# Four half chunks begun on the first two row blocks, idle transposes in the first waits, a third place for x, chunk 3 by halves

### What does this kernel compute?

```python
deg = jnp.maximum((adj != 0).astype(jnp.float32).sum(-1), 1.0)
h = jnp.maximum(_layernorm(x), 0.0)
x = x + _L0_gnn_ref(h, adj, wr, wd, b0)     # leaky_relu(A_norm @ [h_top @ wr ; h_bottom @ wd] + b0), A = adj + I
h = jnp.maximum(_layernorm(x), 0.0)
x = x + _L1_gnn_ref(h, adj, W1, b1)         # (a_norm @ h) @ W1.T + b1
h = jnp.maximum(_layernorm(x), 0.0)
x = x + _L2_gnn_ref(h, adj, W2, b2)         # tanh((A_norm @ h) @ W2.T + b2), A = adj + I
h = jnp.maximum(_layernorm(x), 0.0)
x = x + _L3_gnn_ref(h, adj, deg, W3, b3)    # relu((a_norm @ h + h) @ W3 + b3), a_hat = adj + I
```

### What was edited?

The units are cut and ordered anew, and the first burst may hold eight steps and several units:

```diff
+FIRST_BURST = 8
-PARKED = ((7, 0, 0, 2), (7, 1, 0, 4), (6, 1, 0, 4), (6, 0, 0, 6), (5, 1, 0, 6), (5, 0, 0, 6), (4, 1, 0, 6), (4, 0, 0, 6))
-UNITS = PARKED + ((7, 0, 2, 12), (7, 1, 4, 14), (6, 1, 4, 16), (6, 0, 6, 18), (5, 1, 6, 18), (5, 0, 6, 18),
-                  (4, 1, 6, 18), (4, 0, 6, 18), (3, 0, 0, 18), (3, 1, 0, 18))
+PARKED = ((7, 0, 0, 2), (7, 1, 0, 2), (6, 1, 0, 2), (6, 0, 0, 2), (5, 1, 0, 4), (5, 0, 0, 4), (4, 1, 0, 6), (4, 0, 0, 6))
+UNITS = PARKED + ((7, 0, 2, 8), (7, 1, 2, 8), (6, 1, 2, 8), (6, 0, 2, 12), (5, 1, 4, 14), (5, 0, 4, 16),
+                  (7, 0, 8, 18), (7, 1, 8, 18), (6, 1, 8, 18), (4, 1, 6, 18), (4, 0, 6, 18), (3, 0, 0, 18), (3, 1, 0, 18))
...
-        while len(steps) < BURST and u < len(UNITS) and at < min(UNITS[u][3], there):
+        most = FIRST_BURST if j == 1 else BURST
+        while len(steps) < most and u < len(UNITS) and at < min(UNITS[u][3], there):
             steps.append((u, at))
             at += 1
-        if u < len(UNITS) and at == UNITS[u][3]:
-            u += 1
-            at = UNITS[u][2] if u < len(UNITS) else 0
+            if at == UNITS[u][3]:
+                u += 1
+                at = UNITS[u][2] if u < len(UNITS) else 0
+
+                if j % 2 and j > 1:
+                    break
```

```diff
+                if UNITS[u][3] < first_left[ch, c]:
+                    dve.wait_ge(partial_copied, parked_as[ch, c] + 1)
+                    at = parking(parked_as[ch, c])
+                    V.tensor_tensor(at, partial_bank[:, :], at, ALU.add).then_inc(partial_copied, 1)
+                    return
...
-                for u in ended_in[2 * i - 1] if i > 0 else []:
+                for u in ended_in[2 * i - 1] if i > 1 else ended_in[1] if i == 0 else []:
                     take_partial(u)
```

Transposes whose result nobody reads stand in TensorE's first three waits:

```diff
+WAITS = (18, 8, 18)
...
+            def keep_turning(times):
+
+                for _ in range(times):
+                    nc.tensor.transpose(bank[0][:, 0:P], ident[:, :], ident[:, :])
+
             pe.wait_ge(ident_made, 1)
+            keep_turning(WAITS[0])
             transpose_h(0)
+            keep_turning(WAITS[1])
             pe.wait_ge(wmax_part_made, 1)
...
+            keep_turning(WAITS[2])
             pe.wait_ge(w_in_made, 1)
             input_product(0)
```

In layer 0 the chunks' x now rotate through three places, so that a load no longer waits for the store of the chunk two before it:

```diff
+        x_third = slots[:, 0:2].rearrange("p s k c -> p (s k) c")
+        def x_of(layer, i, s):
+
+            n = 2 * i + s
+            if layer == 0 and 2 <= n <= 5:
+                return (x_third, x[:, 0], x[:, 1], x_third)[n - 2]
+            return x[:, s]
...
+            sp.wait_ge(hT_done, T // 2)
+            sp.wait_ge(partial_copied, len(UNITS) - 2)
+            sp.dma_start(x_third, rows_of(x_in, 2)).then_inc(x_in_sb[0], 16)
...
+            def load_x_input(n):
+
+                sp.wait_ge(x_stored[(n - 3) % 2], 16 * ((n - 3) // 2 + 1))
+                sp.wait_ge(g_made, n - 2)
+                sp.wait_ge(x_in_sb[n % 2], 16 * (n // 2))
+                sp.dma_start(x_of(0, n // 2, n % 2), rows_of(x_in, n)).then_inc(x_in_sb[n % 2], 16)
...
-                    if i < NC - 1:
-                        load_x(0, i + 1, s)
+                    if 2 * i + s + 3 < NCH:
+                        load_x_input(2 * i + s + 3)
```

Chunk 3 is finished one half of the channels after the other, with the wait for `pooled_unit_made` before its second half:

```diff
+            pe.wait_ge(partial_copied, len(UNITS))
+            for c in range(KT):
+                first = first_left[STREAMED, c]
+                if c == 1:
+                    pe.wait_ge(pooled_unit_made, 2)
+                for j in range(first, T):
+                    done = pool_half(acc(STREAMED)[c], STREAMED, c, j, j == first, j == T - 1)
+                    if (c, j) in ((0, 22), (1, 26)):
+                        untranspose(1 + c)
+            done.then_inc(acc_done, 1)
```

More of the change, by code:

```diff
@@ L113, in build @@
         parked_as = {(ch, c): u for u, (ch, c, _, _) in enumerate(PARKED)}
-        stored = [u for u in range(len(PARKED), len(UNITS)) if UNITS[u][0] > STREAMED]
+        stored = [u for u, (ch, c, _, n) in enumerate(UNITS) if n == first_left[ch, c] and ch > STREAMED]
         partial_dram = nc.dram_tensor("partial_sums", (len(stored), P, CHUNK), F32, kind="Internal").ap()
@@ L418, in store_x @@
                 sp.wait_ge(x_made, layer * NCH + 2 * i + s + 1)
-                sp.dma_start(rows_of(x_dram if layer < 3 else out, ch), x[:, s]).then_inc(x_stored[s], 16)
+                sp.dma_start(rows_of(x_dram if layer < 3 else out, ch), x_of(layer, i, s)).then_inc(x_stored[s], 16)
             def load_x(layer, i, s):
@@ L426, in load_x @@
                     sp.wait_ge(g_made, 2 * (before - 1) + s + 1)
-                sp.dma_start(x[:, s], rows_of(x_in if layer == 0 else x_dram, ch)).then_inc(x_in_sb[s], 16)
+                sp.dma_start(x[:, s], rows_of(x_dram, ch)).then_inc(x_in_sb[s], 16)
+            def load_x_input(n):
[3 more added lines that the diff above has]
+                sp.dma_start(x_of(0, n // 2, n % 2), rows_of(x_in, n)).then_inc(x_in_sb[n % 2], 16)
             def load_block(i, which, src, k):
@@ L770, in _ @@
             nc.tensor.matmul(maxes_all[:, :], power[0:4, :], maxes_diag[0:4, :], start=True, stop=True).then_inc(maxes_made, 1)
-            untransposed_behind = {(3, 20): 1, (3, 30): 2}
+            pe.wait_ge(partial_copied, len(UNITS))
[8 more added lines that the diff above has]
+            done.then_inc(acc_done, 1)
+            untransposed_behind = {}
             for ch in range(STREAMED + 1, NCH):
@@ L774, in _ @@
                 untransposed_behind[ch, min(first + (14 if ch == 5 else 10), T - 1)] = ch - 1
[L776 to L783, removed]
+            for ch in range(STREAMED + 1, NCH - 1):
+                pe.wait_ge(pooled_made, 4)
+                if ch > 4:
+                    pe.wait_ge(pooled_added, {5: 2, 6: 4}[ch])
                 for j in range(T):
@@ L968, in normalize @@
                 b, s = n // 2, n % 2
+                xs = x_of(n // NCH, n % NCH // 2, s)
                 act.wait_ge(ln_made, n + 1)
@@ L976, in normalize @@
                 for q in range(CT):
-                    last = nc.scalar.activation((g_low if s else g_top)[:, q, :], x[:, s, q, :], ACT.Relu,
+                    last = nc.scalar.activation((g_low if s else g_top)[:, q, :], xs[:, q, :], ACT.Relu,
                                                 bias=ln_bias[:, q:q + 1], scale=ln_scale[:, q:q + 1])
@@ L1069, in _ @@
                     act.wait_ge(partial_copied, len(UNITS))
+                    act.wait_ge(x_stored[1], 16 * NC)
                     for l in range(3):
@@ L1163, in take_partial @@
                 if first > 0:
-                    dve.wait_ge(partial_copied, parked_as[ch, c] + 1)
+                    before = max(v for v in range(u) if UNITS[v][:2] == (ch, c))
+                    dve.wait_ge(partial_copied, before + 1)
                     V.tensor_tensor(to, partial_bank[:, :], parking(parked_as[ch, c]), ALU.add).then_inc(partial_copied, 1)
@@ L1286, in add_update @@
                 layer, i, s = n // NCH, n % NCH // 2, n % 2
-                xs = x[:, s]
+                xs = x_of(layer, i, s)
                 if layer in (0, 2):
```

### What did one profiled run look like?

The page is one execution under the profiler, slowest core; times in us unless marked ns, Lnnn a source line. Parts: engine busy times, 40 slices in busy tenths (PEclk is TensorE's granted clock), DMA queues, the critical chain, the costliest instruction groups (busy, mean ns, idle before and its releaser), DMA issues.

```text
span 938.4 us, 11794 instructions
## 1 busy us (share of the span) xinstructions
PE 909.8 (97%) x4614; PEld 454.1 (48%) x4614; DVE 518.8 (55%) x1102; ACT 327.5 (35%) x455; POOL 146.2 (16%) x179
## 2 busy tenths in 40 slices
PE   4899999999999999999999999999999999999997
PEld 2455455545444454545545454554545454554544
DVE  4554444447898867684746346374645652333416
ACT  5767777743443322130312215133333410010101
POOL 2112222242233001010111021222210100000000
PEclk9999999999999999999999999999999999999999
DMA  9999999967775865634362376566465198666421
GB/s 370 393 370 372 382 384 382 398 208 285 275 254 201 286 238 210 258 135 179 127 235 110 103 301 206 179 226 219 166 235 161 43 340 312 180 211 192 160 110 45
DMA packets 83366, 221.48 MB, mean 236 GB/s; under 512 B 21360, under 2 KB 60784, under 8 KB 62832
## 3 DMA queue, kind: packets, MB, share of 16 engines
q1 hardware_dynamic: 73616, 183.52, 54.9%
q0 software_dynamic: 5888, 33.56, 9.2%
q10 hardware_dynamic: 3808, 3.67, 1.2%
HBM read 159.91 MB, written 56.62 MB: 231 GB/s over the span
## 4 chain that ended last, share of the span: by engine, by line
PE 70%; DMA 16%; DVE 5%; ACT 4%; issue 2%; POOL 1%; SPq 0%; ACTq 0%; DVEq 0%
PE bank L864 57%; DMA arena<-in_adj 13%; PE bank L814 6%; PE bank L699 5%; ACT field L928 3%; DMA field<-s_slabs 2%; DMA x_between_layers<-arena 1%; DVE stats L1097 1%; DVE arena L1280 1%; DVE arena L1296 1%; DVE field L1330 0%; DMA arena<-in_x 0%; ACT arena L977 0%; DVE arena L1351 0%; PE bank L692 0%
## 5 line engine op out<-in xcount | busy, mean ns | idle before, releaser
L864 PE MATMUL bank<-field 128*128 128x512 fp8e4 x2688 | 585.1, 379 | 3.2 <-DVE field L1206 2.2
L864 PEld LDWEIGHTS bank<-field 128*128 128x128 f16 x2688 | 262.5, 98 | 316.5 <-DVE field L1206 3.2
L699 PE MATMUL bank<-field 128*128 128x512 fp8e4 x1024 | 230.9, 383 | 1.7 <-DVE field L1144 1.1
L699 PEld LDWEIGHTS bank<-field 128*128 128x128 f16 x1024 | 100.9, 99 | 117.6 <-issue 5.4
L928 ACT ACTIVATE field<-arena,tiny 128x2048 fp8e4<-128x2048 f32 x64 | 128.1, 2002 | 49.9 <-DMA arena<-in_adj 49.9
L1383 DVE TENSOR_TENSOR arena<-bank,arena 128x512 f32<-128x512 f32 x48 | 32.9, 690 | 156.0 <-PE bank L864 108.6
L1031 ACT ACTIVATE arena<-arena,pooled_unit 128x512 f16<-128x512 f32 x47 | 32.6, 718 | 171.2 <-DVE arena L1383 107.6
L1023 ACT COPY arena<-bank 128x512 f32<-128x512 f32 x36 | 20.4, 582 | 187.3 <-PE bank L864 187.2
L977 ACT ACTIVATE arena<-arena,ln_bias,ln_scale 128x256 f32<-128x256 f32 x96 | 49.7, 588 | 71.0 <-DVE ln_bias L1308 71.0
L1388 DVE SCALAR_TENSOR_TENSOR arena<-arena,pooled_unit 128x512 f16<-128x512 f32 x47 | 34.2, 748 | 64.9 <-ACT arena L1031 64.9
L814 PE MATMUL bank<-slots,arena 128*128 128x256 f16 x576 | 67.0, 273 | 0.7 <-DVE arena L1498 0.7
(11 more groups left out here) (110 smaller groups left out, 544.6 us busy)
## 6 DMA issues: line engine op xcount, KB each, us to landing
arena<-in_adj SPq DMA_DIRECT2D x64, 1024.0 KB, 7.0
field<-s_slabs SPq DMA_DIRECT2D x60, 1024.0 KB, 5.1
s_slabs<-field POOLq DMA_DIRECT2D x24, 1024.0 KB, 5.1
x_between_layers<-arena SPq DMA_DIRECT2D x24, 512.0 KB, 3.3
arena<-x_between_layers SPq DMA_DIRECT2D x24, 512.0 KB, 5.4
arena<-in_x SPq DMA_DIRECT2D x8, 512.0 KB, 4.8
s_slabs<-field SPq DMA_DIRECT2D x4, 1024.0 KB, 5.0
raw_blocks<-field SPq DMA_DIRECT2D x4, 1024.0 KB, 9.8
```

Source lines behind the costliest of these rows:

```text
L699: done = nc.tensor.matmul(bank_[:, :], g[:, j, s, c * P:(c + 1) * P], columns(ch, j), start=(first and s == 0), stop=(last and s == 1))
L864: done = nc.tensor.matmul(bank[BANK_OF[k]][:, :], t_at(layer, b)[:, T_PLACE[k], q, h, :], rhs[:, CHUNKS[layer - 1][b] * CT + q, :], start= ...
```

### How long did it take before?

| | before |
|---|---|
| median time (942.26 to 944.04) | 943.02 us |
| profiled execution, its own time | 940.42 us |
| its span | 938.4 us |
| TensorE busy | 909.8 us (97%) |
| VectorE busy | 518.8 us (55%) |
| ScalarE busy | 327.5 us (35%) |
| GpSimd busy | 146.2 us (16%) |
| mean granted TensorE clock | 0.998 |
| 24 matmuls of a stream and its burst, in the chain near 173 us | 5.18 us |
| last conversion of a row block ends | 199.1 us |
| TensorE's last burst ends | about 211.5 us |

### What was predicted before the run?

It took TensorE and the loads as nearly level during streaming, and VectorE as what TensorE waits for later. 943.0 + 5.0 (streaming) + 0.6 (first copies) - 3.3 (VectorE's relief) = 945.3 us, range 939.5 to 949.5.

### What happened to the run time?

The edit cost 1.2% of the run time.

| | before | after |
|---|---|---|
| median time | 942.64 us (941.43 to 944.04) | 953.14 us (951.88 to 954.69) |
| ratio after / before | | 1.0117, 95% interval 1.0094 to 1.0139 |
| span of the profiled execution | 938.4 us | 949.9 us |
| TensorE busy | 909.8 us | 914.0 us |
| VectorE busy | 518.8 us | 521.9 us |

The kernel became 10.5 us slower, and the profiled spans differ by 11.5 us. One execution of one kernel of the experiments (the start alone) took 1629.4 us at a granted clock of 0.556 and is left out of its times.

A forecast was written before the change was run, and what follows sets the result against it.

The forecast's parts named there:

- the turns: First waits: keeping the clock up halves the 2.72 us product and 5.01 us stream; the chain behind comes 1.4 us sooner.
- The relief of VectorE: After the streaming, where TensorE waits for VectorE: x in a third place and lighter last chunks give 3.3 us back.
- The streaming: While the matrix streams in: start lag and new waits, partly absorbed by idle time, make it end about 5 us later.
- The end of the streaming: Behind the last stream: with no burst there, the first copies cost 0.6 us net.
- The chain of four copies at the start: Burst 1: four units on one bank delay VectorE's next pair from 24.59 to about 30.8 us, row blocks 2 and 3 to 37.8.
- net lag of 1.9 us: Start: after six steps done early (2.6 us) and 1 us back from the next burst, the kernel is 1.9 us behind.
- the waits inside bursts: Bursts changing units in the middle wait for VectorE's copy: 0.8 + 3 x 1.6 = 5.6 us of new waits.
- the lighter last chunks: After the streaming: with x in a third place they relieve VectorE, 2.5 us, with neighbours 3.3 us back.
- x in a third place: After the streaming: with the lighter last chunks it relieves VectorE, 2.5 us, with neighbours 3.3 us back.

The follow-up runs named there:

- the start alone: Kernel after, but bursts from 2 on end with their unit and chunks 4 to 7 keep 28, 28, 30, 38 half steps; ratio 1.0050 to before.

### Why was the prediction wrong?

The prediction forecast 945.3 us, slower by 2.3 us than the 943.0 it started from; measured were 953.1 us, slower by 10.5. The direction was right, the size more than four times too small. The main cause is the new order of half-chunk units with its bursts and copies: with the units of before put back alone, the turns, the third place for x and the halves of chunk 3 kept, the kernel took 941.33 us, 0.9991 of before.

Two steps failed. The relief of VectorE was forecast to give 3.3 us back, and that part of the kernel became 1.3 us slower (4.6 us off). The streaming was forecast to end 5 us later and ended 8.7 us later (3.7 off). The end of the streaming was forecast to cost 0.6 us and cost 0.3. The last 1.2 us of the traces' 11.5 are a wait for a load in layer 2 that the forecast did not have and that stays open.

**The chain of four copies at the start** was foreseen (VectorE stands in the copies of burst 1 before it lowers the next pair): row blocks 2 and 3 were forecast to be weighed near 37.8 us, and TensorE's transposes behind them came at 38.8, 1.0 us later. What failed is the next step, that the burst behind would no longer be slow, give 1 us back and leave a net lag of 1.9 us. TensorE had stood still for 4.52 us, and the 20 matmuls behind took 6.46 us, where 20 at 0.216 us each are 4.3 and where they had taken 5.95 before; the granted clock from 39.5 to 46.3 us was 0.69 in the mean, half speed (1.2 GHz) in the first part and full speed (2.4 GHz) in the last. The Trainium skill's page "TensorE: Matmul & The Clock Gate" (Part 1) gives an idle array 1.2 GHz and a busy one 2.4; the rows agree, at both ends of that wait. The lag at the next pair was 5.4 us, of which 0.8 is the wait in burst 2 that the forecast counted among the waits inside bursts; the rest, 4.6 us, stands against the forecast 1.9.

The prediction also left out that ScalarE copies the transposes in its turn among the conversions. It stood 3.67 us, and the loads fell to 328 GB/s from 381 between 34 and 56 us, 3.1 us of load time. In the measured kernel this hole was hidden: TensorE, late by itself, did not wait for a weighed row block between 56 and 200 us. With the waits inside bursts taken away, TensorE waited 4.6 us for weighed row blocks in the same stretch; that the hole is their cause is argued, not shown. A kernel with the four-unit first burst, each later burst ending where its unit ends and the last chunks as heavy as before was 0.50% slower than before, 0.59% (5.5 us) slower than the 941.33 us kernel. That difference holds the chain, but also three units more and twelve steps behind the last stream instead of six, and there is no trace of it; how much is the chain's own is not shown.

**The waits inside bursts** were right in mechanism and nearly in size: 0.8 + 3 x 1.6 = 5.6 us forecast, and in the trace 0.8 in burst 2 and 1.0 + 3 x 1.4 = 5.2 us later, 6.0 in all. Ending each burst from the second on where its unit ends took 4.2 us away by the times and 2.2 us by the traces, as waits for weighed row blocks came in their place. Allowing such changes in eight bursts of the old order cost 8.9 us, with 11.5 us of waits. The 2.0 us that TensorE idled before between 80 and 140 us absorbed part, as the forecast said.

**The streaming** ended 3.7 us later than forecast. Of this 2.7 us are the start (4.6 us of lag instead of 1.9), 0.4 the waits inside bursts (6.0 instead of 5.6), and 0.5 lay in the forecast itself, whose terms 1.9 + 5.6 - 2 make 5.5 and not 5.

**The end of the streaming**, with no burst behind the last stream, has a new wait of 1.06 us and lacks one of 0.61.

**The 3.3 us from relieving VectorE** did not come; the stretch from the first product of layer 1 to the long run of 118 matmuls took 26.3 us, 25.0 before. The step that failed is "the lighter last chunks". The other half of it, x in a third place, worked with the old units: the stretch took 22.9 us, 2.1 less than before, and the part in front of it 1.1 less, together with chunk 3 by halves, from which the third place was not separated. But the new units leave 28, 34, 34, 28 half steps of chunks 4 to 7 for after the streaming, not 28, 28, 30, 38. Only the last chunk became lighter; chunks 5 and 6, which VectorE needs before it, became heavier, and VectorE waited 1.8 and 0.55 us for them in place of 2.5 us for x. The stretch is 26.3 us in all three traces of kernels with the new shares and 22.9 us in both with the old shares and the third place. These differ in the start as well, and the run that kept the start and put the old shares back was faster by 2.1 us with intervals that overlap, so that the 3.4 us are read from traces and not settled by the times.

**The turns** were forecast to bring the first chain forward by 1.4 us, and the first two steps became 3.5 us shorter, of which 1.2 us stood at the next transposes (21.77 us instead of 22.97). None of it reached the end: alone on the kernel before they gave 944.08 us, ratio 1.0019 (1.0000 to 1.0037). There the transposes behind row blocks 2 and 3 came at 34.48 us, not 32.46, behind a load that landed later.

By shares of the time before: four-unit first burst with the three further units +0.59%, changes inside bursts +0.45%, shares of the late chunks +0.22%, turns +0.19%, third place and halves together -0.28% (0.9991 against 1.0019), in all +1.17%. The terms come from differences of neighbouring kernels, so that the sum must close; each has an error of about 0.3%, and only the first two are clear of it.

### What carries over to other kernels?

Work moved forward into idle time is free only if nobody else stands still for it. Four units on one bank put four hand-overs in front of VectorE's next step; follow the in-order engines behind it (here VectorE, TensorE, ScalarE, then the loads) until a wait absorbs the delay or the engine that sets the pace stops. A wait that is removed may only uncover the next one: the 6.0 us of waits inside bursts gave 4.2 us by the times. A single accumulator bank should change hands only where the copying engine gets to it in time: at a burst's end, with other matmuls behind it. And when steps are moved among chunks whose total is fixed, count what is left of each in the order in which the consumer needs them, not the total of the last.

### What did the runs show of the hardware?

The wait in front of the stream and burst of row block 2 was 4.1 to 7.4 us in all seven traces, and the 20 matmuls behind it took 5.4 to 7.0 us instead of 4.3 in every one. The longest wait (7.36 us) had 5.57 us behind it and a wait of 4.52 us up to 6.98, so that the length of the wait alone does not say what the matmuls behind it take.

In all five kernels with the turns that have a usable trace, the conversion of the eighth half row block waited 2.0 to 2.5 us for its load and began at 28.5 to 29.0 us. In the two without turns it waited 0.4 and 0.9 us and began at 26.9 and 27.1. The row of the kernel with nothing but the turns:

```profile
28.95 2.00 ACT L937 ACTIVATE field<-arena,tiny 128x2048 fp8e4<-128x2048 f32 x1 [2.49 <-DMA arena<-in_adj]
```

The queue that loads instructions moved 0.02 MB between 20 and 32 us in all five and does not appear there in the two without turns. It goes with the late load, but no run separates the two, so the cause is open.

The time of the loads also differs between executions of like kernels: the last conversion ended at 199.1 us before, 199.4 us with the old units put back and 205.8 us with nothing but the turns, and the profiled executions of the latter two lay 2.1 us under and 2.7 us over their medians. A difference of 2 us between two single traces means little in this kernel; the medians have to carry it.
